# Tiled low-rank output weights, made in the layer before, in place of a copy through memory

### What is the reference?

```python
x = x + einsum('bsi,boi->bso', x, weight[ids0])                       # layer 0: each batch's own weight
x = x + (einsum('bti,oi->bto', x, W1) + b1 + 2 * (x @ A1[ids1]) @ B1[ids1])   # layer 1: shared weight, rank 16
x = x + (einsum('bsi,oi->bso', x, W2) + b2 + coeff * (x @ sign(mask)))  # layer 2: a mask for each batch
x = x + (einsum('bsd,od->bso', x, W3) + b3 + (x @ A3[ids3]) @ B3[ids3])       # layer 3: shared weight, rank 16
```

### What was edited?

The input tables lb1 and lb3 (B of layers 1 and 3) are tiled eight times along their 16 rows, so that one load brings a batch's B to all 128 partitions. The upper 64 partitions get the high part and the lower 64 the low part, in place. B of layer 3 is loaded and split early in layer 0, stored to kept_b in four transfers of 512 KB, and loaded again from there in layer 2 by SyncE's queue. B of layer 1 is loaded and split late in layer 0, into the same tile, and used from there. GpSimd's queue has no low-rank transfer in layer 2 any more. The steps that keep W2 in memory are spread wider over layer 0. The first batch's last four input loads go from SyncE's queue to the head of GpSimd's.

```diff
-COPIES = STACK
-
-W2_AT = [1 + 3 * o // 2 for o in range(OT)]
+LORA_B_FROM = (3, 11)
+
+W2_AT = [1 + 4 * (o // 2) + o % 2 for o in range(OT)]
 FIRST_UNIT = (0, OWN, OWN + PRODUCTS, 2 * OWN + PRODUCTS)
...
         kept_lo = [nc.dram_tensor(f"kept_lo{n}", [PRODUCTS, P, UNIT], F32, kind="Internal").ap() for n in range(2)]
-        kept_b = nc.dram_tensor("kept_b", [2 * QUAD * RANK, D], F32, kind="Internal").ap()
+
+        kept_b = nc.dram_tensor("kept_b", [P, QUAD * D], F32, kind="Internal").ap()
...
-            def load_lora(g, layer, a_table, b_table):
-                rows = rows_of(g, 1 + layer // 2, a_table.shape[0])
+            def load_lora_a(g, layer, table):
+                rows = rows_of(g, 1 + layer // 2, table.shape[0])
                 n = shared_layer(g, layer)
...
                     sp.wait_ge(lora_ready, n)
-                    sp.wait_ge(lora_added, 4 * OT // 2 * n)
                 for b in range(QUAD):
-                    sp.dma_start(lora_a_raw[:, b * KT * RANK:(b + 1) * KT * RANK], pick(a_table, rows[b])).then_inc(
+                    sp.dma_start(lora_a_raw[:, b * KT * RANK:(b + 1) * KT * RANK], pick(table, rows[b])).then_inc(
                         lora_loaded, 16)
-                    sp.dma_start(lora_b_raw[b * RANK:(b + 1) * RANK, 0:D], pick(b_table, rows[b])).then_inc(
-                        lora_loaded, 16)
+
+            def load_lora_b(g, layer, table):
+                rows = rows_of(g, 1 + layer // 2, table.shape[0])
+                if layer == 1:
+
+                    sp.wait_ge(lora_b_kept, 16 * QUAD * (g + 1))
+                elif g:
+
+                    sp.wait_ge(lora_added, 4 * HT * 2 * g)
+                for b in range(QUAD):
+                    sp.dma_start(lora_b_raw[:, b * D:(b + 1) * D], pick(table, rows[b])).then_inc(lora_b_loaded, 16)
+
+            def reload_lora_b(g, b):
+
+                sp.wait_ge(lora_added, 4 * HT * (2 * g + 1))
+                sp.dma_start(lora_b[:, b * D:(b + 1) * D].bitcast(F32), kept_b[:, b * D:(b + 1) * D]).then_inc(
+                    lora_b_ready, 16)
...
             sp.dma_start(ids_sb[:, :], ids).then_inc(ids_loaded, 16)
-            for k in range(HT, KT):
-                sp.dma_start(first_tile(k, 0), x[KT + k, :, 0:TOKENS]).then_inc(first_loaded[0][k], 16)
             sp.wait_ge(ids_loaded, 16)
...
                             sp.dma_start(val_tile(o, 0), x[o, :, :]).then_inc(x_loaded[o], 16)
+                    if i == RAW + 2:
+                        load_lora_b(g, 3, lb3)
                     if i == OWN // 2 - 4:
-                        load_lora(g, 1, a1, lb1)
+                        load_lora_a(g, 1, a1)
+                    if i == OWN // 2 + OT:
+                        load_lora_b(g, 1, lb1)
                 for i in range(PRODUCTS):
...
                     if i == OWN // 2 - 4:
-                        load_lora(g, 3, a3, lb3)
+                        load_lora_a(g, 3, a3)
+                    if i % HT == 0 and OT <= i < OT + QUAD * HT:
+                        reload_lora_b(g, (i - OT) // HT)
                 for i in range(PRODUCTS):
...
-            def keep_lora(g, layer):
-                pool.wait_ge(lora_b_split, shared_layer(g, layer) + 1)
-                pool.dma_start(kept_b[:, :], lora_h[:, :].bitcast(F32)).then_inc(lora_b_kept, 16)
-
-            def copy_lora(g, layer):
-
-                pool.wait_ge(lora_b_kept, 16 * (shared_layer(g, layer) + 1))
-                for q in range(2 * COPIES):
-                    h = q // COPIES
-                    src = kept_b[h * QUAD * RANK:(h + 1) * QUAD * RANK, :].rearrange("(b r) n -> r b n", b=QUAD)
-                    dst = lora_b[q * RANK:(q + 1) * RANK, :].bitcast(F32).rearrange("r (b n) -> r b n", b=QUAD)
-                    pool.dma_start(dst, src).then_inc(lora_b_ready, 16)
+            def keep_lora_b(g, b):
+                n = 2 * QUAD * g + b + 1
+                pool.wait_ge(lora_b_top, n)
+                pool.wait_ge(lora_b_lo, n)
+                if g:
+
+                    pool.wait_ge(lora_b_ready, 16 * QUAD * g)
+                pool.dma_start(kept_b[:, b * D:(b + 1) * D], lora_b[:, b * D:(b + 1) * D].bitcast(F32)).then_inc(
+                    lora_b_kept, 16)
...
                     load_w2(g, w)
-                    if w == TILES - 3:
-                        keep_lora(g, 3)
-                    if w == TILES - 2:
-                        copy_lora(g, 3)
...
+            for k in range(HT, KT):
+                pool.dma_start(first_tile(k, 0), x[KT + k, :, 0:TOKENS]).then_inc(first_loaded[0][k], 16)
             for k in range(KT):
...
                 keep_w2(o)
+
+                for b in range(QUAD):
+                    if o + 1 < OT and W2_AT[o] <= LORA_B_FROM[0] + b < W2_AT[o + 1]:
+                        keep_lora_b(0, b)
                 if o + AUX < OT:
                     load_plain_w2(o + AUX)
-            keep_lora(0, 1)
-            copy_lora(0, 1)
             for i in range(PRODUCTS):
...
                 reload(0, (2, 1), n)
-            keep_lora(1, 1)
-            copy_lora(1, 1)
+            for b in range(QUAD):
+                keep_lora_b(1, b)
             masked_weights(1, 0)
...
                 n = shared_layer(g, layer)
-                act_e.wait_ge(lora_loaded, 16 * QUAD * 2 * (n + 1))
+                act_e.wait_ge(lora_loaded, 16 * QUAD * (n + 1))
                 copy(lora_a[:, :].rearrange("p (k h r) -> p k h r", h=2, r=RANK)[:, :, 0, :],
...
-            def lora_b_part(g, layer):
-
-                copy(lora_h[0:P // 2, :], lora_b_raw[0:P // 2, 0:D], LORA_SCALE[layer]).then_inc(lora_b_hi, 1)
+            def lora_b_part(g, layer, b):
+                n = 2 * QUAD * g + (QUAD if layer == 1 else 0) + b
+                cols = slice(b * D, (b + 1) * D)
+                act_e.wait_ge(lora_b_loaded, 16 * (n - b + QUAD))
+                if n:
+
+                    act_e.wait_ge(lora_b_lo, n)
+                copy(lora_h[P // 2:P, :], lora_b_raw[P // 2:P, cols], LORA_SCALE[layer]).then_inc(lora_b_hi, 1)
+                copy(lora_b[0:P // 2, cols], lora_b_raw[0:P // 2, cols], LORA_SCALE[layer]).then_inc(lora_b_top, 1)
...
-                act_e.wait_ge(lora_b_ready, 16 * 2 * COPIES * (shared_layer(g, layer) + 1))
+                act_e.wait_ge(lora_b_lo, 2 * QUAD * (g + 1))
                 b = bank_sets(layer)[1]
...
                         lora_a_part(g, layer + 1)
-                        lora_b_part(g, layer + 1)
+                    if layer == 0:
+                        for l, first in zip((3, 1), LORA_B_FROM):
+                            if first <= t < first + QUAD:
+                                lora_b_part(g, l, t - first)
                 if layer == 2:
...
-            def lora_b_part(g, layer):
-                dve.wait_ge(lora_b_hi, shared_layer(g, layer) + 1)
+            def lora_b_part(g, layer, b):
+                n = 2 * QUAD * g + (QUAD if layer == 1 else 0) + b
+                cols = slice(b * D, (b + 1) * D)
+                dve.wait_ge(lora_b_hi, n + 1)
                 nc.vector.scalar_tensor_tensor(
-                    lora_h[P // 2:P, :], lora_b_raw[0:P // 2, 0:D], LORA_SCALE[layer],
-                    lora_h[0:P // 2, :].bitcast(F32), ALU.mult, ALU.subtract).then_inc(lora_b_split, 1)
+                    lora_b[P // 2:P, cols], lora_b_raw[P // 2:P, cols], LORA_SCALE[layer],
+                    lora_h[P // 2:P, :].bitcast(F32), ALU.mult, ALU.subtract).then_inc(lora_b_lo, 1)
...
                         lora_a_part(g, layer + 1)
-                        lora_b_part(g, layer + 1)
+                    if layer == 0:
+                        for l, first in zip((3, 1), LORA_B_FROM):
+                            if first <= t < first + QUAD:
+                                lora_b_part(g, l, t - first)
                 if layer == 0:
...
                         pe.wait_ge(h_ready, 2 * n + 2)
-                        pe.wait_ge(lora_b_ready, 16 * 2 * COPIES * (n + 1))
+                        if layer == 1:
+                            pe.wait_ge(lora_b_top, 2 * QUAD * (g + 1))
+                            pe.wait_ge(lora_b_lo, 2 * QUAD * (g + 1))
+                        else:
+                            pe.wait_ge(lora_b_ready, 16 * QUAD * (g + 1))
                         low_rank_out(2, 0, b[2])
...
         "a3": a3.reshape(-1, RANK, KT, P).transpose(0, 3, 2, 1).reshape(-1, P, KT * RANK),
-        "lb1": np.asarray(L1_cond_lora_Bs),
-        "lb3": np.asarray(L3_cond_lora_B_w).transpose(0, 2, 1),
+        "lb1": np.tile(np.asarray(L1_cond_lora_Bs), (1, P // RANK, 1)),
+        "lb3": np.tile(np.asarray(L3_cond_lora_B_w).transpose(0, 2, 1), (1, P // RANK, 1)),
     }
...
     nc = bacc.Bacc("TRN2", target_bir_lowering=False, num_devices=1)

...
```

More of the change, by code:

```diff
@@ L231, in build @@
         lora_a_hi = sem("lora_a_hi")
+        lora_b_loaded = sem("lora_b_loaded")
+        lora_b_top = sem("lora_b_top")
         lora_b_hi = sem("lora_b_hi")
```

(2 more changed lines are left out.)

### Where does the old version spend its time?

How to read it: one execution, slowest core, us unless ns; L and a number is a source line. 1 busy time by engine, 2 the same in 40 slices (tenths; PEclk the granted TensorE clock), 3 DMA queues, 4 the chain that set the end, 5 groups by cost and what they waited for, 6 DMA issues and landing times.

```text
span 807.0 us, 12029 instructions
## 1 busy us (share of the span) xinstructions
PE 732.8 (91%) x4800; PEld 674.7 (84%) x4800; DVE 518.8 (64%) x586; ACT 404.2 (50%) x511; POOL 104.6 (13%) x201
## 2 busy tenths in 40 slices
PE   4999996999999945999999998699999999099998
PEld 4999985888999945888899998588889999098886
DVE  5676858948889825994848674372388996156112
ACT  6554544445789824645335452333458996053210
POOL 4011221121001021131430020000000102000010
PEclk9999998999999977999999999799999999689999
DMA  9998999696588795969998579735547889853633
GB/s 320 329 340 293 326 164 406 227 349 251 200 290 283 269 160 205 362 218 399 376 379 297 182 212 189 307 107 207 185 131 253 299 284 218 197 209 132 230 108 131
DMA packets 63531, 202.22 MB, mean 251 GB/s; under 512 B 7778, under 2 KB 14946, under 8 KB 63474
## 3 DMA queue, kind: packets, MB, share of 16 engines
q1 hardware_dynamic: 40722, 123.23, 45.5%
q0 software_dynamic: 22176, 77.69, 30.7%
q10 hardware_dynamic: 576, 0.52, 0.2%
HBM read 157.37 MB, written 44.04 MB: 250 GB/s over the span
## 4 chain that ended last, share of the span: by engine, by line
PE 62%; DMA 22%; DVE 9%; SPq 3%; issue 3%; POOL 1%; ACT 0%; DVEq 0%
PE bank L1135 19%; PE bank L1136 19%; PE bank L1137 19%; DMA aux<-kept_w 8%; DMA w_lo_f<-w_dram 4%; DMA kept_w<-aux 4%; DVE w_lo L809 3%; DVE w_lo_f L856 3%; PE bank L1200 3%; DMA w_hi<-kept_hi 2%; PE bank L1207 2%; DMA kept_b<-lora_h 1%; DMA w_lo_f<-mask_dram 1%; DMA aux<-w_dram 1%; POOL lora_b L461 1%
## 5 line engine op out<-in xcount | busy, mean ns | idle before, releaser
L1135 PE MATMUL bank<-act,w_hi 128*128 128x256 f32 (+1 forms) x1472 | 471.0, 320 | 63.2 <-DVE w_lo L809 43.8
L1136 PE MATMUL bank<-act,w_hi 128*128 128x256 f32 (+1 forms) x1472 | 469.3, 319 | 0.0
L1137 PE MATMUL bank<-act,w_lo 128*128 128x256 f32 (+1 forms) x1472 | 468.7, 318 | 0.0
L1135 PEld LDWEIGHTS bank<-act,w_hi 128*128 128x128 f32 x1472 | 285.6, 194 | 81.3 <-DVE w_lo L809 45.0
L1137 PEld LDWEIGHTS bank<-act,w_lo 128*128 128x128 f32 x1472 | 285.1, 194 | 18.2
L1136 PEld LDWEIGHTS bank<-act,w_hi 128*128 128x128 f32 x1472 | 285.7, 194 | 16.3
L549 ACT ACTIVATE w_hi<-w_lo_f 128x1024 fp32r<-128x1024 f32 (+1 forms) x149 | 155.3, 1047 | 139.2 <-DVE w_lo_f L856 51.2
L809 DVE TENSOR_TENSOR w_lo<-w_lo_f,w_hi 128x1024 fp32r<-128x1024 f32 x147 | 179.1, 1222 | 63.5 <-ACT w_hi L549 63.3
L856 DVE SCALAR_TENSOR_TENSOR w_lo_f<-w_lo_f,coeff_sb,aux 128x1024 f32<-128x1024 f32 x64 | 82.0, 1282 | 76.6 <-DMA aux<-kept_w 50.1
L546 ACT ACTIVATE val<-bank,bias 128x512 f32<-128x512 f32 x96 | 64.4, 682 | 100.5 <-PE bank L1137 100.5
L549 ACT ACTIVATE act<-val 128x512 fp32r<-128x512 f32 (+1 forms) x120 | 70.7, 599 | 65.2 <-DVE val L871 35.7
(11 more groups left out here) (42 smaller groups left out, 268.2 us busy)
## 6 DMA issues: line engine op xcount, KB each, us to landing
w_lo_f<-w_dram SPq DMA_DIRECT2D x91, 512.0 KB, 6.6
w_lo_f<-mask_dram SPq DMA_DIRECT2D x64, 512.0 KB, 4.6
aux<-kept_w POOLq DMA_DIRECT2D x32, 512.0 KB, 5.4
kept_hi<-w_hi POOLq DMA_DIRECT2D x28, 512.0 KB, 7.0
kept_lo<-w_lo POOLq DMA_DIRECT2D x28, 512.0 KB, 8.6
w_lo<-kept_lo SPq DMA_DIRECT2D x28, 512.0 KB, 3.9
w_hi<-kept_hi SPq DMA_DIRECT2D x28, 512.0 KB, 4.6
lora_b<-kept_b POOLq DMA_DIRECT2D x32, 256.0 KB, 13.5
```

The costliest lines, as they stand in the source:

```text
L1135: nc.tensor.matmul(dst, lhs_hi, moving_hi, start=start, stop=False, skip_group_check=more)
L1136: nc.tensor.matmul(dst, lhs_hi, moving_lo, start=False, stop=False, skip_group_check=more)
L1137: return nc.tensor.matmul(dst, lhs_lo, moving_hi, start=False, stop=stop, skip_group_check=more)
```

### How fast was the old version?

| what | value |
|---|---|
| median of 3 runs | 808.58 us |
| the profiled execution's own time | 808.8 us |
| its span | 807.0 us |
| PE busy | 732.8 us (91%) |
| VectorE, ScalarE busy | 518.8 us, 404.2 us |
| DMA moved | 202.22 MB, mean 251 GB/s |
| share of the chain that ended last: PE, DMA, VectorE | 62%, 22%, 9% |
| lora_b<-kept_b, 32 transfers of 256 KB | 13.5 us from issue to landing (median) |
| first matmul | 11.53 us into the span |

### What did the forecast say?

PE was taken to bound the kernel nearly everywhere, so its waits counted. Sum: 808.6 - 40 (layer 2 waits) - 2 (clock) - 8 (lora_h, kept_hi) - 0.5 (start) + 8 (added work) = 766 us; range 755 to 783 us.

### Faster or slower?

The kernel now needs 8.0% less time.

The changed kernel takes 743.18 us (median of 4 runs, 742.56 to 743.96) against 808.43 us for the kernel before (median of 4): a ratio of 0.9198, with a 95% interval of 0.9178 to 0.9218. The profiled execution has a span of 740.8 us against 807.0 us, so 66.2 us went.

What follows compares the result with a forecast made beforehand.

Steps and rivals of the forecast that it cites:

- the clock: Layer 2: 2 us more back because PE no longer restarts at a lower clock after its waits.
- the two waits outside layer 2: Waits on lora_h (7.9 us) and kept_hi (7.8 us), behind DMA engines clogged by copies in layer 0: half, 8 us, gone.
- the cost of the added work: Layer 0: 3.5 MB more per group, 12 us of transfers; charged 7 us in the first group, 1 us in the second.
- mechanism for layer 2: Layer 2 ends: the last W2 unit is queued behind eight low-rank copies in GpSimd's queue, taking 22.5 and 25.1 us to land.
- The two waits at the ends of layer 2: PE's waits on low parts of weights, one per group, 43.8 us with four small ones: about 40 us back.
- The start: Kernel start: the first unit is issued sooner, which may give 0.5 us.
- The way to a slower kernel: SyncE's queue blocked by B's stores and 2 MB blocks; PE starves 25 us in each layer 0 stage: 812 us; slower 0.03.

### Why was the prediction right in its direction and wrong in its size?

**What failed, in short.** The prediction expected a gain of 42.5 us, and the profiled spans differ by 66.2 us. Three terms of its sum were mis-sized: the clock (2 us said, 10.5 us measured), the two waits outside layer 2 that it took as half gone (8 us said, 15.7 us measured), and the cost of the added work (8 us said, 4 us measured), which rested on DMA engines "with no room". Its mechanism for layer 2, the place of the copies in a queue, holds only for slow transfers, and what made them slow was their form.

**The main cause.** The kernel before copied each low-rank B from memory to the stacked tile in eight transfers of 256 KB to 16 neighbouring partitions each. While those in layer 2 of the first group were in flight, the DMA engines were full and moved 105 to 190 GB/s in most slices instead of some 400, and three loads of another queue took 14.3 us; the last W2 unit of layer 2 took 22.5 us, and 25.1 us in the second group, instead of about 5, and PE stood still. Leaving three of the four sets of copies out of the kernel before, with the small load, split and store of B that belong to them (all low-rank products then use the first B), took it from 807.35 to 749.37 us. In the changed kernel, which has no such transfer and takes 743.18 us, the form of layer 3's reload alone is worth 26 us when it stands in the old place: 746.45 us with four transfers to all 128 partitions, 772.09 us with eight to 16 partitions. In layer 2 of the second group the change gained 22.6 us, and the narrow transfers in the old place bring back 13.4 us; the other 9 us went with B being split and stored late, ahead of the last W2 units in GpSimd's queue, and no run changed that alone.

**The two waits at the ends of layer 2: right in size, half right in the reason.** The prediction took back about 40 of the 43.8 us that PE waited for low parts of weights. The waits at the two ends were 20.6 and 19.9 us and are gone; 2.0 us of such waits are left, in layer 0, with a new wait of 1.9 us on act. It blamed the place of the copies, in GpSimd's queue ahead of the last W2 unit. With wide reloads (to all partitions) at that very place the kernel took 746.45 us, 3 us over the changed kernel; with narrow ones (to 16 partitions) at the early place, in SyncE's queue, it took 755.16 us; and with narrow ones at the old place 772.09 us. So the place costs 17 us with narrow transfers, and with wide ones 3 us by the medians.

**The clock: mis-sized.** The prediction gave 2 us for PE's return at full clock. PE's busy time fell by 9.4 us (732.8 to 723.4 us) for the same 4800 matmuls. These are rows of the kernel before: three stretches, each from the low-rank products of one shared layer to those of the next, and two windows near the waits (window, its length, busy us of PE, PE's weight loads, VectorE, ScalarE and GpSimd, then granted clock, DMA share and GB/s):

```profile
119.10:332.76 213.66, 185.16 (x1203) 170.25 (x1202) 161.32 (x171) 129.94 (x160) 28.95 (x55) 0.94 0.81 268
332.76:524.70 191.94, 182.27 (x1202) 167.55 (x1201) 124.26 (x143) 82.71 (x104) 33.60 (x63) 0.97 0.86 288
524.70:727.28 202.58, 182.66 (x1202) 168.42 (x1201) 128.50 (x134) 114.34 (x142) 11.99 (x23) 0.95 0.67 208
...
312.00:330.00 18.00, 18.00 (x109) 16.57 (x109) 15.83 (x18) 12.55 (x15) 3.20 (x6) 0.93 0.81 299
...
690.00:706.00 16.00, 0.92 (x4) 0.92 (x5) 3.40 (x3) 1.06 (x1) 0.00 (x0) 0.50 0.77 201
```

In the changed kernel PE is busy 179.8, 179.9 and 179.9 us in the same stretches, at a granted clock of 1.00. The last row is at the lower of the two levels, 1.2 GHz, while PE hardly works; the row from 312 to 330 us is PE busy without a gap and still at 0.93, after a wait of 17.2 us. A wait was thus dearer than its length. PE's idle time in the three stretches was 28.5, 9.7 and 19.9 us and is 0.3 us in all after the change, and its busy time fell by 5.3, 2.4 and 2.8 us beside that. These 10.5 us I put down to the clock; the 9.4 us over the whole kernel are less, as PE's busy time in the first stretch grew by 1.1 us. The prediction counted the clock of layer 2 alone, and too little.

**The waits on lora_h and on kept_hi: mis-sized.** These two waits (7.9 us in layer 1 of the first group, 7.8 us ahead of layer 1 of the second) stand outside layer 2. The prediction said that the copies clog the DMA engines there too, and took half of the 15.7 us as gone. All of it went. With the later copies left out the wait on kept_hi was gone and the one on lora_h, behind the copies that were left, stayed at 6.7 us. The wider spacing of the W2 steps is not what removed it, as with the old spacing it was 1.2 us. The mechanism was read from the trace (full engines at 238 GB/s from 90 to 115 us), and the halving had no ground in a row: with the copies gone, nothing was left to wait for.

**The cost of the added work in layer 0: mis-sized, from a wrong reading.** The prediction charged 7 us in the first group, since 3.5 MB more had to pass DMA engines that "have no room", and 1 us in the second. (By the transfers it is 3.25 MB: 6 MB in layer 0 in place of 2.75 MB, as the old 256 KB load of B goes too.) The windows of the kernel after, with the same columns, show what room there was:

```profile
30.00:60.00 30.00, 28.55 (x236) 28.34 (x237) 27.09 (x35) 23.78 (x29) 4.25 (x8) 1.00 1.02 404
41.00:65.20 24.20, 21.88 (x181) 21.47 (x180) 23.84 (x29) 22.21 (x27) 4.24 (x8) 1.00 1.01 388
60.00:90.00 30.00, 28.07 (x222) 27.87 (x221) 21.85 (x26) 16.94 (x21) 3.69 (x7) 0.94 0.96 354
...
385.00:470.00 85.00, 84.78 (x707) 84.58 (x706) 64.78 (x72) 55.46 (x64) 5.36 (x10) 1.00 0.89 323
```

From 30 to 60 us the engines moved 404 GB/s, where the kernel before had them busy at 0.92 with 312 GB/s. PE idles 3.4 us from 30 to 90 us (1.5 us before), and from its first matmul to the low-rank products of layer 1 it needs 3.3 us more (110.9 against 107.6 us). In the second group PE idles 0.2 us in layer 0, and the stretch is 180.1 us against 179.6 us in the kernel with the later copies left out. So 3.3 us were paid in the first group and 0.5 us in the second, not 8. (The first figure is no finer than 2 us: five kernels with the same layer 0 reach the low-rank products between 119.6 and 121.4 us.) A busy share near 1.0 was read as "no room", and it said only that something held the engines. From 41 to 65 us it is VectorE that has no room, busy 23.8 of 24.2 us: four splits of B, 1.22 us each, stand in the chain there.

**The start: right, a little small.** 0.5 us was said; the first matmul comes at 10.3 us, not 11.5 us, as SyncE issues the first unit at 2.9 us, not 4.0 us.

**The way to a slower kernel** that was named, SyncE's queue blocked by the stores of B and by 2 MB of loads ahead of own units, is there and small. One load of an own unit takes 13.4 us behind the loads of B (26.6 to 40.0 us), and the ring of seven slots covers all but the idle time above.

Together: 8.5 us too little for the clock, 8 us too little for the two other waits, 2 us too little for the waits on low parts of weights (1.8 us of them stood at the end of layer 0 in the second group), 4 us too much for the added work and 0.7 us too little for the start make the 23 us between 766 and 743 us.

### What carries over to other kernels?

Look at the rate that goes with a busy share: engines full at 170 GB/s in a kernel that reaches 400 GB/s elsewhere may be held by one kind of transfer. Here removing it ended waits also in stages where it was not what PE waited for. Write a tile from memory with transfers over all partitions, even if the input must be tiled eight times and 5 MB more be moved; neighbouring groups of 16 partitions are the form to avoid. A transfer that waits for a late result holds back the loads behind it in its queue: here the last W2 unit was issued some 10 us later by it. When a wait of PE is priced, add what the rows show of its clock behind it: here 2 to 5 us for a stretch with 10 to 28 us of waits.

### What did the runs show of the hardware that was not expected?

Transfers to 16 neighbouring partitions were slow and slowed the others, and the same number of transfers of the same size, to every eighth partition, were less so: 755.16 against 747.24 us, with landings of 8.7 against 6.3 us (median). The Trainium skill, page SBUF — State Buffer, section Door 1: The DMA port swizzle, says that bandwidth depends on how many of 16 ports the partitions reach and has partitions 0 to 15 on four of them, with an asymptote of 109 GB/s. The trace of the kernel before agrees: 105 to 146 GB/s in most slices with the copies in flight. With eight narrow transfers in GpSimd's queue in the changed kernel it was 164 to 235 GB/s in most slices; other loads passed beside them. By the page's formula, an estimate, two transfers on every eighth partition, four apart, reach all 16 ports; the run with them agrees in its direction.

Other transfers were slow beside them: in the kernel before, three loads of 512 KB that went to all partitions landed in 14.3 us beside the copies, where the median over the whole kernel is 6.6 us.

One core alone moved 404 GB/s for 30 us, reads and writes of memory together, and PE, ScalarE and VectorE went on beside it with 1.5 us of idle PE time.
